# One hop between the two tiles of a pair, and eleven hops ahead of the first pair, in a graph kernel's second nucleus step

**Profile.** The page is one execution under the profiler, slowest core; times in us unless marked ns, Lnnn a source line. Parts: engine busy times, 40 slices in busy tenths (PEclk is TensorE's granted clock), DMA queues, the critical chain, the costliest instruction groups (busy, mean ns, idle before and its releaser), DMA issues. The chain is left out here.

```text
span 2927.3 us, 34194 instructions
## 1 busy us (share of the span) xinstructions
PE 2523.9 (86%) x12752; PEld 1590.9 (54%) x12752; DVE 1731.6 (59%) x2274; ACT 1219.9 (42%) x1670; POOL 631.3 (22%) x392
## 2 busy tenths in 40 slices
PE   5859868888866999769998799997799998999799
PEld 2348768888843778634444534443344444444367
DVE  0760099999847334545552079999999831333235
ACT  5100186667514122212222273887888411333132
POOL 0030169999902700000000024222000000000000
PEclk6989989999999999979999889998899999999899
DMA  6100011011013602400001301003000003332212
GB/s 259 43 3 1 30 44 44 30 44 35 10 47 115 198 19 90 130 14 16 13 16 32 110 29 49 27 36 122 8 19 19 19 18 133 97 93 90 72 40 87
DMA packets 78368, 168.32 MB, mean 58 GB/s; under 512 B 10497, under 2 KB 12545, under 8 KB 73985
## 3 DMA queue, kind: packets, MB, share of 16 engines
q1 hardware_dynamic: 75920, 162.23, 16.4%
q10 hardware_dynamic: 2304, 4.20, 0.4%
HBM read 125.37 MB, written 41.03 MB: 57 GB/s over the span
## 5 line engine op out<-in xcount | busy, mean ns | idle before, releaser
L607 PE MATMUL hd_ps<-hd_V,hd_B 128*128 128x198 bf16 x4096 | 381.2, 257 | 83.2 <-POOL hd_V L643 54.5
L607 PEld LDWEIGHTS hd_ps<-hd_V,hd_B 128*128 128x128 fp8e4 x4096 | 372.9, 101 | 91.6 <-POOL hd_V L643 57.8
L621 ACT ACTIVATE hd_B<-hd_s1b,steep_s 128x2048 fp8e4<-128x2048 f32 x160 | 304.5, 1988 | 122.7 <-PE hd_ps L607 119.8
L1622 PE MATMUL n_banks<-X,AT 128*128 128x512 bf16 x1536 | 338.4, 380 | 0.0
L580 DVE TENSOR_SCALAR hd_B<-hd_s1b,minus_s 128x2048 fp8e4<-128x2048 f32 x96 | 199.2, 2141 | 139.1 <-DMA hd_s1b<-s_rows 139.1
L1639 PE MATMUL n_banks<-X,n_WT 128*128 128x512 f32 x512 | 245.7, 631 | 30.3 <-ACT n_WT L1736 30.3
L1622 PEld LDWEIGHTS n_banks<-X,AT 128*128 128x128 fp8e4 x1536 | 150.8, 98 | 183.2 <-issue 3.3
L153 PE MATMUL cs_psY<-cs_w,cs_xT 128*128 128x512 f32 x512 | 234.7, 602 | 15.4 <-ACT cs_xT L2107 11.4
L1357 PE MATMUL n_banks<-X,n_WT 128*128 128x512 f32 x512 | 229.7, 596 | 7.0 <-ACT n_WT L1396 7.0
L494 PE MATMUL lo_ps<-lo_V,AT 128*128 128x264 bf16 x1536 | 177.0, 277 | 32.2 <-DVE lo_V L486 31.3
L817 PE MATMUL l_ps<-l_X,l_slots 128*128 128x512 f32 x768 | 177.8, 394 | 6.7 <-DVE l_X L810 6.7
(11 more groups left out here) (267 smaller groups left out, 3844.1 us busy)
## 6 DMA issues: line engine op xcount, KB each, us to landing
raw<-in_adjT SPq DMA_DIRECT2D x16, 1024.0 KB, 7.7
hd_s1b<-s_rows SPq DMA_DIRECT2D x16, 1024.0 KB, 4.6
ns_raw<-in_adj SPq DMA_DIRECT2D x64, 256.0 KB, 3.1
l_rows<-x SPq DMA_DIRECT2D x32, 256.0 KB, 2.7
Xf<-n_obuf SPq DMA_DIRECT2D x32, 256.0 KB, 2.0
cs_in<-Xf SPq DMA_DIRECT2D x32, 256.0 KB, 2.8
cs_in<-Xa SPq DMA_DIRECT2D x32, 256.0 KB, 2.7
Xf_parts<-n_parts SPq DMA_DIRECT2D x16, 384.0 KB, 2.3
```

What stands on the lines that cost most here:

```text
L607: last = nc.tensor.matmul(ps[q][:, i // 2, (i % 2) * PARTS * BOTH:(i % 2 + 1) * PARTS * BOTH], B[h % 2][:, j, (q * QT + i) * P:(q * QT + i ...
L621: last = nc.scalar.activation(B[h % 2][:, j, :], s1b[h % 2][:], ACT.Sigmoid, bias=gat.steep_s2[:, j, h:h + 1], scale=STEEP, saturate=False)
L1622: last = nc.tensor.matmul(out, k.AT[:, j, node * P:(node + 1) * P], k.X3[:, j, n, :], start=False, stop=j == NT - 1 and n == PARTS - 1)
```

**Starting point.**

| what | us |
|---|---|
| median of three runs | 2929.26 |
| the profiled execution | 2929.06 |
| its span in the profile | 2927.3 |
| TensorE busy in the span | 2523.9 (86%) |
| VectorE busy | 1731.6 (59%) |
| ScalarE busy | 1219.9 (42%) |
| TensorE's work from the first to the last pair, 1817.6 to 2436.0 us: its busy time | 558.24 of 618.40 |
| VectorE's busy time in the same stretch | 518.54 |
| ScalarE's busy time in the same stretch | 425.83 |

**Computes.**

```python
def _adj_from_feats(Xa, W1, W2, W3):
    logits = (Xa @ W1) @ W2 @ (Xa @ W3).T / TAU
    order = jnp.argsort(-logits, axis=1)
    vals = jnp.take_along_axis(logits, order, axis=1)
    csum = jnp.cumsum(jax.nn.softmax(vals, axis=1), axis=1)
    k_i = jnp.sum(csum < P_TOP, axis=1) + 1          # P_TOP = 0.9
    ...                                              # all but the first k_i of a row set to -inf
    return jax.nn.softmax(masked, axis=1)

for s in range(STEPS):                               # STEPS = 2
    A = _adj_from_feats(Xa, W1, W2, W3)
    Xf = R @ Xf
    Xa = A @ Xa
    Z = Z + (Xf @ U1s[s] + Xa @ U2s[s])
```

**Modification.** One of the eleven hops that now stand ahead of the first pair comes from behind the last pair; the hops behind the pairs are 3, 2, 2, 3, 3, 3, 3, 2. The first hop of each pair moves between the pair's two tiles on TensorE, and the numbering of the output buffers, the order of the stores and ScalarE's order of work follow. No operation is added or removed.

```diff
-    HOPS_FIRST = 10
-    HOPS_AFTER = (3, 3, 1, 3, 3, 3, 3, 3)
+    HOPS_FIRST = 11
+    HOPS_AFTER = (3, 2, 2, 3, 3, 3, 3, 2)
...
     def hop_out(m):
         p = sum(m >= f for f in first_hop)
-        return m + PAIR * p
+        return m + PAIR * p - (m in first_hop)
     def xa_out(t):
-        return first_hop[t // PAIR] + t
+        return first_hop[t // PAIR] + t + t % PAIR
...
@@ SyncE
-                for t in range(p * PAIR, (p + 1) * PAIR):
-                    store(tile_rows(Xa_next, t), xa_out(t))
+                store(tile_rows(Xa_next, p * PAIR), xa_out(p * PAIR))
                 for m in range(first_hop[p], first_hop[p + 1]):
                     store_hop(m)
                     if m == NT - 1:
                         load_parts()
+                    if m == first_hop[p]:
+                        store(tile_rows(Xa_next, p * PAIR + 1), xa_out(p * PAIR + 1))
...
@@ TensorE
                 apply(p * PAIR, (p + 2) * PAIR + 1)
+                hop(first_hop[p])
                 apply(p * PAIR + 1)
                 if (p + 3) * PAIR < NT:
                     logits((p + 3) * PAIR)
-                for m in range(first_hop[p], first_hop[p + 1]):
+                for m in range(first_hop[p] + 1, first_hop[p + 1]):
                     hop(m)
...
@@ ScalarE
                     copy_xa(t)
+                    add_above(two, 0)
+                    decide(two, 0)
+                    expect(one, 2)
+                    count_above(one, 2)
+                    copy_hop(hops[0])
                     copy_weights(t + 1, 0)
                     copy_weights(t + 1, 1)
-                    add_above(two, 0)
-                    decide(two, 0)
+                    add_above(one, 2)
+                    decide(one, 2)
                     copy_weights(t + 1, 2)
-                    expect(one, 2)
-                    count_above(one, 2)
-                    copy_weights(t + 1, 3)
-                    add_above(one, 2)
                     expect(two, 1)
                     count_above(two, 1)
-                    copy_xa(t + 1)
-                    decide(one, 2)
+                    copy_weights(t + 1, 3)
                     add_above(two, 1)
                     decide(two, 1)
+                    copy_xa(t + 1)
...
-                        copy_hops(hops, r - 3, r - 2)
+                        copy_hops(hops, r - 2, r - 1)
...
-                    copy_hops(hops, ROUNDS - 3, len(hops))
+                    copy_hops(hops, ROUNDS - 2, len(hops))
```

More of the change, by code:

```diff
@@ L1845, in _ @@
                     copy_xa(t)
+                    copy_hop(first_hop[p])
                     for c in range(GROUPS):
```

**Effect.** Run time went up by 1.1%.

The changed kernel took 2962.43 us (median of four runs, 2960.80 to 2968.66) against 2930.30 us before (median of four, one run more than the three given above): ratio 1.0114, 95% interval 1.0097 to 1.0132, so 32 us slower. The profiled execution after was the longest of its four (2968.66 us, span 2966.9), so its rows stand further from those of before than the medians do: 2968.66 - 2929.06 = 39.6 us between the two profiled executions, 32.1 us between the medians.

The account below looks back on a forecast made before the run. Three engines nearly level: VectorE's selection paces the first pairs, ScalarE's searches from the fifth on, TensorE finishes last. The eighth pair's search 32 us later, less 11 us of tail, gives 21 us more: 2,950 us, range 2,930 to 2,966.

Parts of the forecast that it names:

- The tail loses one hop: Behind the last pair: one hop fewer stands there, so 11 us come off the tail.
- TensorE's short waits in second tiles shrink: On TensorE, within the pairs: its short waits for turned weights in second tiles shrink; no size of its own given.
- ScalarE's chain starts 10 us late: Ahead of the first pair: ScalarE must copy out the eleventh hop before its next search, so its chain starts 10 us late.
- The load lands 38 us after the third pair's weights: Third pair, hop 16: 6 MB load lands 38 us after the weights, TensorE wants it after 25; some 12 us standstill.
- 2 to 3 us more for each search: ScalarE's searches: waits for the early hop and a second tile ending 11 us later; some 8 us in the last three.
- The sum: Along ScalarE, VectorE and tail: fifth pair's search 24 us later, eighth's 32 us later; 32 - 11 = 21 us more.
- The strongest way to the other side: ScalarE's reserve swallows early delays, load in time, shorter tail and removed waits: about 2,915 us; faster by over 0.2%: 0.13.

**Why the prediction was right in its direction and some 12 us short.**

The forecast was 2,950 us, in a range from 2,930 to 2,966; the changed kernel took 2962.43 us.

The main cause: the stage goes at the pace of ScalarE's search for the pair two ahead. The hop between the two tiles put TensorE's 11 us of hop, and a second tile that starts that much later, in the middle of ScalarE's fixed order of work, and ScalarE stood waiting: 13.55 us of waits for TensorE's results in one search against 6.88 before, while its busy time in the stretch stayed at 426 us. VectorE's wait for search results grew from 10.9 to 57.5 us. That ScalarE's search sets the pace is shown by a run in which three counts (passes of ScalarE over a tile's values) were added to each of its six searches in the kernel before: 40.0 us more work made the kernel 36 us slower. That its waits are a large part of the loss is shown by moving ready work ahead of them: with hop 16, the first one that needs the 6 MB load, put back behind its pair, this alone took the kernel from 2951.8 to 2937.6 us.

Point by point, what was forecast against what came:

- The tail loses one hop, 11 us: right. From the last weights to the next stage's first matmul it took 2442.90 - 2369.01 = 73.9 us before and 2481.24 - 2418.29 = 63.0 after: 10.9 less. With the counts of hops changed alone the kernel took 2919.8 us, 8.7 less than before.
- TensorE's short waits in second tiles shrink: right for those (2.11 to 3.11 us before in the first six pairs, 0.47 after). But its waits in the first tiles of the second to the seventh pair grew to between 8 and 15 us, since ScalarE came late to them: all its waits for turned weights went from 30.3 to 73.4 us.
- ScalarE's chain starts 10 us late, behind the eleventh hop: right as an event, the first search beside a pair starts at 1830.08 us, at 1817.72 before. But the sum charged it nearly in full, and with the counts changed alone the result for the eighth pair came only 6.5 us later: before, ScalarE had stood idle for 1.2 and 3.7 us ahead of the second and the third of these searches, and that was reserve.
- The load lands 38 us after the third pair's weights, and TensorE and ScalarE stand still some 12 us: the landing was right, 18.7 + 18.1 = 36.8 us. The wait was smaller than forecast, 6.7 us on TensorE, because TensorE, held up by ScalarE at the first tile, came to hop 16 only 30 us after the weights. ScalarE waited 11.2 us there, against 2.8 in other pairs. With hop 16 put back behind both tiles of that one pair the kernel took 2951.8 us, 10.7 us less.
- "2 to 3 us more for each search", from ScalarE's waits for the early hop and the later second tile, is the step that failed, as a size: it was 6.67 us in a search read to the end, and 84.0 against 78.6 us on the average of the last three. The waits that the forecast had in mind do make 2.4 us: 2.78 at the early hop and 3.04 - 1.64 at the second tile's end, less 3.02 - 1.23 at the copies within that tile. It left out three others. The first later hop now ends after ScalarE wants it, 2.01 us. TensorE, with one hop fewer to do between two pairs, idles 10 us ahead of the pair's first weight matmuls, and this first group of eight then takes 5.94 us against 3.67, which reaches ScalarE as a first copy wait of 3.33 against 1.06 us. These two are the other 4.3 us. And in the first search ScalarE waited another 5.5 us for GpSimd: the third hop needs the output buffer that the first hop's splitting still holds.
- The sum: ScalarE's result for the eighth pair was put 32 us later and came 49.0 us later in the profiled execution; with 10.9 us off the tail that is 38.1 us there, and 32.1 us by the medians, where 21 were forecast. In the traces the result for the second pair is taken 3.4 us later, and the six searches behind it are 16.5, 3.7, 9.1, 4.7, 6.7 and 4.9 us longer than before. The first is the largest: the changed counts alone lengthen it by 6.2 us, and the wait for GpSimd is 5.5. The third has the load in it. What the forecast had put at 8 us for the last three was 16.
- The strongest way to the other side, that ScalarE's reserve swallows the early delays and the shorter tail wins, is what the changed counts do by themselves (2919.8 us). With the new order the reserve was too small for waits that came anew in each search. Of the 16.8 us that TensorE had stood before the fourth pair, 12 went, but it then stood 14.8 us for ScalarE's first copy in that pair, 2.5 before.

Occupancy would have named other engines. The Trainium skill, page "Perfetto Trace Analysis", section "Identifying the Most-Contended Engine", says to find the bottleneck by the time that an engine spends executing. Here VectorE was busy for 518.5 of 618.4 us and ScalarE for 425.8, and yet work added to ScalarE reached the end almost whole: in this stretch the busy share did not show how little room ScalarE had. No run added work to VectorE or TensorE, so how near they are to the limit is not shown. The Trainium skill, in the section "Optimization Strategy" of the same page, tells the reader to look for the gaps and what ends them; with that the trace agrees, by the 6.67 us found both in the gaps and in the spacing.

What stays open: the last 17.8 us between the changed kernel with hop 16 put back and ready work moved ahead of ScalarE's waits (2937.6 us) and the kernel before with the new counts alone (2919.8 us). From the result for the second pair to that for the eighth the traces of these two differ by 18.6 us: 7.5 in the first search (95.1 against 87.6 us), where ScalarE still waits 4.3 us for GpSimd, and 11.1 in the other five, with waits for TensorE (in one of them 82.0 us from result to result against 78.2). That removing these waits gives back the whole rest was not tried.

**What to carry to other kernels.**

An engine that works through a fixed order and waits in it can set the pace at 69% busy: compare the periods of the engines, work and waits together, not their busy shares. Before moving a piece of work between two steps of one engine, walk through the order of the engine that copies its results: every microsecond that it then waits inside the pacing loop is paid in each turn, while a late start is paid once and may be absorbed. And when a mended wait gives nothing, look whether the time has only moved to the next fixed arrival, here a load behind which 6.5 us gained had shrunk to 1.3, before the theory is dropped.

**What had not been expected of the hardware.**

A pacing engine's delay cost more than itself, through TensorE's clock. These are stretches of the kernel after (TensorE's busy time, granted clock, DMA share, GB/s): the end of a wait of 15.46 us in the second pair, the first eight weight matmuls behind it, and the work that followed them.

```profile
1916.00:1922.00 6.00, 0.00 (x0) 0.50 0.30 115
1922.20:1928.80 6.60, 6.58 (x9) 0.56 0.00 1
1928.80:1935.00 6.20, 6.20 (x18) 1.00 0.21 75
```

The clock of the wait, 0.50, is the lower of its two levels (1.2 of 2.4 GHz), and the eight matmuls behind it ran mostly at that level (0.56 on the mean) and took 6.57 us. In the fifth pair, after a wait of 10.01 us, the same eight took 5.94 us at 0.61; in the same place of the kernel before, after a wait of 2.55 us, they took 3.67 us at 1.00. ScalarE waits for what follows them, and stood 2.3 us longer in the kernel after (3.33 against 1.06 us). The length of that one wait does not tell the clock by itself: in the kernel before the second tile of the third pair, behind a wait of 2.11 us, had 5.37 us at 0.68, and that of the second pair, behind 3.11 us, had 3.67 us at 1.00. In the kernel after, the first eight weight matmuls of every second tile take 3.67 us; the 1.70 us less than 5.37 is most of the 1.79 us that ScalarE's copy waits within that tile shrank by.

VectorE's probes were slower in a pair beside which GpSimd splits hops. Before, in the first searched pair, the first of the two probe forms took 2653 ns on the mean, and 2350 ns in a pair with no splits. The Trainium skill, page "SBUF — State Buffer", section "Who interferes with whom", says that a VectorE instruction with two SBUF inputs contends with a GpSimd instruction that reads SBUF; these probes read two such inputs, and the traces fit, but no run here took the splits away.
